# A perceiver-style network on one core: the first batch's scores and half of its first top-32 computed within the last units of the experts before it

**Trace summary.** One profiled execution on the slowest core, in us unless ns is written; L12 is line 12 of the kernel. 1 busy time (PEld: TensorE's weight loads), 2 busy tenths in 40 slices (PEclk: granted clock), 3 DMA queues, 4 the chain that ended last, 5 costly groups with the idle time before them and its releaser, 6 DMA issues. The chain is left out here.

```text
span 2235.8 us, 29982 instructions
## 1 busy us (share of the span) xinstructions
PE 2108.4 (94%) x11788; PEld 1407.2 (63%) x11788; DVE 965.3 (43%) x1954; ACT 694.4 (31%) x1386; POOL 485.8 (22%) x531
## 2 busy tenths in 40 slices
PE   7989999999999998999999998888889987999998
PEld 3545555555555544688888874344446645999998
DVE  6555656656556502520000007999942045421210
ACT  2435545545455411320110104455423113111111
POOL 0000000000000001179889813322223011000010
PEclk9999999999999999999999999899999997999999
DMA  6101222221212243288888766444250121565652
GB/s 224 44 21 48 73 75 54 75 86 40 80 45 72 72 135 123 65 334 316 323 317 319 309 226 216 144 142 133 89 204 20 44 92 67 218 251 208 264 197 82
DMA packets 130803, 326.85 MB, mean 146 GB/s; under 512 B 39605, under 2 KB 88789, under 8 KB 111466
## 3 DMA queue, kind: packets, MB, share of 16 engines
q1 hardware_dynamic: 98664, 295.17, 36.5%
q10 hardware_dynamic: 29298, 21.19, 3.0%
q0 software_dynamic: 2704, 8.59, 1.1%
HBM read 302.89 MB, written 20.91 MB: 145 GB/s over the span
## 5 line engine op out<-in xcount | busy, mean ns | idle before, releaser
L939 PE MATMUL r_bank<-a_xn,a_probs_T 128*128 128x384 f32 (+1 forms) x832 | 304.4, 492 | 5.0 <-ACT a_mixed L689 5.0
L868 PE MATMUL a_sc<-a_wk_centred,a_ctx_T 128*128 128x512 f32 x624 | 287.7, 597 | 2.3 <-DVE a_keys L484 2.3
L939 PEld LDWEIGHTS r_bank<-a_xn,a_probs_T 128*128 128x128 f32 (+1 forms) x832 | 149.5, 191 | 118.3 <-issue 58.2
L2108 PEld LDWEIGHTS c_gate_up<-c_h_rows,r_weights 128*128 128x128 f32 x1920 | 218.0, 192 | 7.7 <-issue 7.7
L2108 PE MATMUL c_gate_up<-c_h_rows,r_weights 128*128 128x128 f32 x1920 | 219.3, 275 | 0.0
L2023 DVE TENSOR_TENSOR c_hidden_T<-c_silu,c_gate_up 128x512 f32<-128x512 f32 x38 | 26.1, 688 | 361.2 <-PE c_gate_up L2108 361.2
L868 PEld LDWEIGHTS a_sc<-a_wk_centred,a_ctx_T 128*128 128x128 f32 x624 | 112.6, 192 | 108.9 <-issue 104.5
L2515 PE MATMUL f_ring<-f_picked_T,r_weights 128*128 128x160 f32 x1024 | 143.5, 300 | 0.0
L2530 PE MATMUL f_ring<-f_hidden,f_w 128*128 128x160 f32 x1024 | 141.4, 300 | 0.4 <-ACT f_hidden L2416 0.4
L2515 PEld LDWEIGHTS f_ring<-f_picked_T,r_weights 128*128 128x128 f32 x1024 | 139.9, 190 | 0.2
L2530 PEld LDWEIGHTS f_ring<-f_hidden,f_w 128*128 128x128 f32 x1024 | 139.3, 190 | 0.9 <-ACT f_hidden L2416 0.6
(11 more groups left out here) (541 smaller groups left out, 3302.1 us busy)
## 6 DMA issues: line engine op xcount, KB each, us to landing
r_weights<-in_L_ffn_W SPq DMA_DIRECT2D x64, 1024.0 KB, 6.7
c_w_down<-in_L_ffn_W SPq DMA_DIRECT2D x34, 1024.0 KB, 7.5
r_weights<-in_L_ffn_W SPq DMA_DIRECT2D x16, 2048.0 KB, 8.3
f_w<-in_L_ffn_W SPq DMA_DIRECT2D x16, 2048.0 KB, 8.9
a_ctx_T<-in_ctx_T SPq DMA_DIRECT2D x48, 384.0 KB, 3.6
a_xn<-in_ctx SPq DMA_DIRECT2D x24, 768.0 KB, 7.2
d_context<-in_ctx SPq DMA_DIRECT2D x8, 2304.0 KB
cd_context_T<-in_ctx_T SPq DMA_DIRECT2D x21, 768.0 KB, 11.6
```

Source lines behind the costliest of these rows:

```text
L868: last = pe.matmul(key_bank(b, t), ctx_T[:, n % AHEAD, k, cols], wk_centred[:, k, :], start=(k == 0), stop=(k == KC - 1))
L939: ins = pe.matmul(mix[:, 0:DC], probs_T[0:m, t, p * P:(p + 1) * P], xn[0:m, b % 2, t, :], start=(t == 0), stop=(t == CT - 1))
L2108: last = pe.matmul(gate_up[2 * (u % 2) + part][:, at], w_wide[:, i % WIDE_RING, k, at], h[:, k, :], start=(k == 0), stop=(k == KD - 1))
```

**Timings so far.**

| what | value |
|---|---|
| time, median of 3 runs | 2233.59 us (2233.33 to 2241.38) |
| the profiled execution | 2237.45 us, its span 2235.8 us |
| PE busy | 2108.4 us (94%) |
| PEld busy | 1407.2 us (63%) |
| DVE busy | 965.3 us (43%) |
| ACT busy | 694.4 us (31%) |
| POOL busy | 485.8 us (22%) |
| PE, DVE busy from 1250 to 1340 us | 90.00 and 6.19 us |
| PE, DVE busy from 1450 to 1500 us | 43.68 and 49.08 us, granted clock 0.88 |

**Reference program.**

```python
# third: shared expert and the two best of 8 experts
out = shared
for e in range(E_ROUTED):
    out = out + cw[..., e:e + 1] * _expert(x, Wg[e], Wu[e], Wd[e])
...
# fourth: x_text is x normalized, x_vision is 8 x 1601 x 384, H = 4 heads of 32
Q = (x_text @ Wq).reshape(Bb, Tt, H, DH)
K = (x_vision @ Wk).reshape(Bb, Gg, H, DH)
scores = jnp.einsum('bthd,bghd->bhtg', Q, K) / np.sqrt(DH).astype(np.float32)
scores = jnp.where(vision_mask[:, None, None, :], scores, -jnp.inf)
topv, topi = jax.lax.top_k(scores, K_TOP)          # K_TOP = 32
probs = jax.nn.softmax(topv, axis=-1)
attn = jnp.zeros_like(scores).at[bi, hi, ti, topi].set(probs)
attn_mean = attn.mean(axis=1)
V = x_vision @ Wv
c_t = jnp.einsum('btg,bgd->btd', attn_mean, V)
x = layernorm(x_text, g_norm_in, b_norm_in)
scale_in, shift_in = jnp.split(c_t @ W_film_in + b_film_in, 2, axis=-1)
x = x * (1.0 + mod_gate * scale_in) + mod_gate * shift_in
```

**Modification.** Scores and the pick of row 0 of the first batch are made in the last units of the experts: keys behind both parts of unit UNITS-3, the first tile's norm, turn and query there, the scores within unit UNITS-2, and two rounds of the pick in each of the last two units. The sparse attention starts with the pick of row 1, into which the norm of the other three tiles is put, and batch 1's keys come ahead of the rest of the queries. Working tensors share room with others. Small loads are issued ahead of big ones in the two causal attentions; the rotary tables are loaded a stage earlier and POOL turns heads 0 to 2 in place of 2 and 3; the capacity experts load a mask that POOL made; one load of the FiLM weights comes later and one of the experts' earlier; two activations load a table ahead.

```diff
--- before.py
+++ after.py
...
@@ -1338,18 +1337,16 @@
             return ring_out[use_of[what] % 4]
 
         SIDE_IN = 16 * (2 if rope else 3)
-        BY_POOL = (2, 3)
+        BY_POOL = (0, 1, 2)
 
         @block.sync
         def _(sp):
-            if rope:
-                sp.dma_start(cos[:], d["rope_cos"]).then_inc(side_in, 16)
-                sp.dma_start(sin[:], d["rope_sin"]).then_inc(side_in, 16)
-            else:
+            if first:
                 sp.dma_start(bias[:], d[bias_dram + "_qk"]).then_inc(side_in, 16)
                 sp.dma_start(bias_v[:], rows(d[bias_dram + "_v"])).then_inc(side_in, 16)
                 sp.dma_start(bias_o[:], rows(d[bias_dram + "_o"])).then_inc(side_in, 16)
             if first:
+                sp.wait_ge(side_in, SIDE_IN)
                 sp.dma_start(wo[:], d[wo_dram]).then_inc(o_in, 16)
             route.load(sp, d, w_route)
...
 
                     wait_full(dve, "proj", n)
-                    if n == NQK - 1:
-                        dve.wait_ge(heads_ready, 3)
-                    other = half[:, n % 2, :]
+                    other = half[:, n, :]
                     own.did(dve.stream_shuffle(other, flat(place("proj", n)), SWAP_HALVES))
-                    own.did(dve.tensor_tensor(qk_T[:, n, :], flat(place("proj", n)), cos[:], ALU.mult))
+                    own.did(dve.tensor_tensor(qk_T[:, n, :], flat(place("proj", n)), cos, ALU.mult))
                     own.wait()
                     dve.sem_inc(out("proj", n), 1)
                     if n in BY_POOL:
                         dve.sem_inc(crossed, 1)
                         continue
-                    own.did(dve.tensor_tensor(other, other, sin[:], ALU.mult))
+                    own.did(dve.tensor_tensor(other, other, sin, ALU.mult))
                     own.wait()
                     dve.tensor_tensor(qk_T[:, n, :], qk_T[:, n, :], other, ALU.add).then_inc(heads_ready, 1)
...
             if first:
+                act.wait_ge(side_in, SIDE_IN)
                 act.dma_start(wv[:], d[v_dram]).then_inc(v_in, 16)
...
             root(3)
+            act.activation(warm[:], g.eps[:], ACT.Sigmoid if first else ACT.Exp)
             put_head(3)
...
@@ -1855,6 +1855,7 @@
             sp.dma_start(bias[:], rows(d["L0_ffn_rb"])).then_inc(r_in, 16)
             sp.dma_start(table[:], rows(d["route_table"])).then_inc(table_in, 16)
 
+            load_down(sp, 0, 0)
             sp.wait_ge(zeroed, 1)
             sp.dma_start(g.dispatch_dram.rearrange("(n p) d -> p n d", p=P),
...
             sp.wait_ge(keys_in, keys.load(sp, d, keys_in))
+            lead.next_context_on_sync(sp, d, keys)
...
             ss.on_gpsimd(pool)
+            lead.clear_on_gpsimd(pool, g)
             for i in range(2):
                 pool.wait_ge(y_stored[i], 16 * (ROUTED // 2 + (ROUTED % 2 if i == 0 else 0)))
...
+            lead.mask_on_gpsimd(pool)
...
+                if u == UNITS - 3:
+                    gather_tiles(range(0, 1))
+                    lead.norm_on_vector(dve, g, lead_stats, lead_mv, lead_rstd)
+                    gather_tiles(range(1, NT))
+                if u == UNITS - 2:
+                    lead.pick_on_vector(dve, 0, range(0, 2))
                 if u == UNITS - 1:
-                    for t in range(NT):
-                        for k in range(TOP):
-                            dve.wait_ge(gathered[t * TOP + k], 16)
-                            own.did(dve.scalar_tensor_tensor(out=g.x[:, t, :], in0=picked[:, t * TOP + k, :],
-                                                             scalar=share[:, k, t:t + 1], in1=g.x[:, t, :],
-                                                             op0=ALU.mult, op1=ALU.add))
-                            own.wait()
+                    lead.pick_on_vector(dve, 0, range(2, 4))
                 for t in front + back:
                     if last_unit[t] + 1 == u:
...
                         act.dma_start(g.y_dram[j * P:(j + 1) * P, :], y_rows[:, j % 2, :]).then_inc(y_stored[j % 2], 16)
+                if u == UNITS - 4:
+                    lead.loads_on_scalar(act, d)
+                if u == UNITS - 3:
+                    lead.put_keys(act, g, lead_k_T, range(4))
+                    lead.root_on_scalar(act, g, lead_mv, lead_rstd)
+                    lead.put_turned(act, g)
+                    lead.put_queries(act, g)
+                    lead.put_scores(act, g, 0)
+                if u == UNITS - 2:
+                    for c in (1, 2, 3):
+                        lead.put_scores(act, g, c)
...
         def _(pe):
@@ -2103,11 +2127,18 @@
                     for f in range(KD):
                         if (u, part, f) == (0, 1, 2):
                             count_chosen()
+                        if u == UNITS - 2 and (part, f) in LEAD_SCORES:
+                            lead.scores_on_tensor(pe, g, lead_k_T, LEAD_SCORES.index((part, f)))
                         at = slice(f * P, (f + 1) * P)
                         for k in range(KD):
                             last = pe.matmul(gate_up[2 * (u % 2) + part][:, at], w_wide[:, i % WIDE_RING, k, at],
                                              h[:, k, :], start=(k == 0), stop=(k == KD - 1))
                     last.then_inc(wide_done if part else gate_full, 1)
+                    if (u, part) == (UNITS - 3, 0):
+                        lead.keys_on_tensor(pe, g, keys, keys_in, (rows_out, ROUTED), (0, 1))
+                    if (u, part) == (UNITS - 3, 1):
+                        lead.keys_on_tensor(pe, g, keys, keys_in, (rows_out, ROUTED), (2, 3))
+                        lead.turn_on_tensor(pe, g)
 
             def turn_rows(t):
                 j = t - FRONT
@@ -2140,8 +2171,12 @@
             for u in range(UNITS + 1):
                 if u < UNITS:
                     wide(u)
+                if u == UNITS - 2:
+                    lead.scores_on_tensor(pe, g, lead_k_T, 3)
                 if u:
                     down(u - 1)
+                if u == UNITS - 3:
+                    lead.query_on_tensor(pe, g)
...
+            sp.dma_start(earlier[:], d["earlier_tokens"]).then_inc(earlier_in, 16)
             sp.dma_start(g.dispatch_dram[0:TOK, :].rearrange("(t p) d -> p t d", p=P), g.hn[:]).then_inc(hn_stored, 16)
...
-            pool.memset(earlier[:], 1.0).then_inc(pool_own, 1)
-            pool.wait_ge(pool_own, 2)
-            pool.affine_select(out=earlier[:], in_=earlier[:], compare_op=ALU.is_gt, fill=0.0, base=0,
-                               pattern=[[P, NT], [-1, TOK]], channel_multiplier=1).then_inc(pool_own, 1)
             pool.wait_ge(hn_stored, 16)
...
             dve.wait_ge(r_in, 48)
-            dve.wait_ge(pool_own, 3)
+            dve.wait_ge(earlier_in, 16)
...
 
-            sp.dma_start(wq[:], d["L1_xattn_Wq"]).then_inc(wq_in, 16)
-            sp.wait_ge(mask8_ready, 1)
-            for r in range(2):
-                sp.dma_start(mask8[r * SEQ:r * SEQ + NB, :], d["mask_ctx1"]).then_inc(mask_in, 16)
-            load_turned(1)
             load_context(0)
             early.load(sp, d)
             films.load(sp, d)
@@ -2864,6 +2885,8 @@
...
             for b in range(1, NB):
                 load_context(b)
+                if b == 1:
+                    films.load_out(sp, d)
                 if b + 3 < NB:
                     load_turned(b + 3)
...
             def to_shares(b, r):
                 pool.wait_ge(exped, 2 * b + r + 1)
-                sc = scores[:, b % KEEP, r, :]
+                sc = lead.scores[:, r, :] if b == 0 else scores[:, b % KEEP, r, :]
                 pool.tensor_tensor(sc, sc, left[:, r, :], ALU.subtract).then_inc(probs_ready, 1)
...
-            measure(0)
...
-            dve.wait_ge(norm.normed, NT)
-            second.stats_on_vector(dve, g.hn)
+            def norm_rest():
+                for t in range(1, NT):
+                    measure(t)
+                dve.wait_ge(norm.own, NT - 1)
+                for t in range(1, NT):
+                    dve.bn_aggr(norm.mv[:, t, :], norm.stats[:, t, :]).then_inc(norm.measured, 1)
+                dve.wait_ge(norm.rooted, 1)
+                dve.reciprocal(norm.rstd[:, 1:NT], norm.rstd[:, 1:NT]).then_inc(norm.inverted, 1)
+                dve.wait_ge(norm.inverted, 1)
+                for t in range(1, NT):
+                    normalize(t)
+                dve.wait_ge(norm.normed, NT - 1)
+
...
             for b in range(NB):
-                pick(b, 0, (lambda: invert(b - 1)) if b else lambda: None)
+                if b == 0:
+                    dve.sem_inc(picked, 1)
+                    pick(0, 1, norm_rest)
+                    second.stats_on_vector(dve, g.hn)
+                    continue
+                pick(b, 0, lambda: invert(b - 1))
                 pick(b, 1, (lambda: last_shares(0)) if b == NB - 1 else lambda: None)
...
-            root(slice(0, 1), 1)
-            put_keys(0, (0,))
-            put_normed(0)
-            root(slice(1, NT), NT)
```

(145 more changed lines are left out.)

170 lines of the change are left out of this document (135 added, 35 removed).

**After the run.** Run time went up by 0.51%.

The changed kernel took 2251.56 us (median of 8 runs, 2249.46 to 2253.96) against 2241.02 us (8 runs, 2233.33 to 2243.76) for the kernel before, which was timed again beside it. The ratio is 1.0051, 95% interval 1.004 to 1.0062: 10.5 us slower. The profiled execution of the changed kernel has a span of 2251.4 us, with 961.0 us of DVE and 2111.8 us of PE in it. Executions of the same code differ by some us (the last down product of the experts starts at 1348.44 in the profile of the kernel before, and at 1354.47 in one of a kernel that differs from it only behind that point), so where a few us matter lengths are taken from a common point inside a stage.

The account below looks back on a forecast made before the run. It took PE as the limit in the last expert units, then DVE in the sparse attention; 15 us lost, less 2 for later waits and 9 for side parts, gave +4 us: 2238 us, between 2222 and 2250.

Parts of the forecast that it names:

- DVE's stop: At batch 1's first overwrite in sparse attention: DVE idles some 23 us for POOL's subtraction, turning the gain into 15 us lost.
- the PE work in the experts: Last expert units: 15.6 us of added PE work plus 1 to 3 us of waits move the stage border from 1358 to 1375.5.
- the credit for the side parts: Waits at rotary tables and heads (5.5 and 3.5 us) and token mask (part of 7.7), plus small loads first: 9 us go.
- DVE's saving: Start of the sparse attention: lead-in of 16.2 us and one pick of 14.6 us removed, together 30.8 us of DVE time.
- The prediction's other way: Film input begins as early after the border as before: 5 us DVE saving stands, side gains reach 12 us, 2217 us.
- its later waits: DVE's later waits on ACT for its totals in the sparse attention, 6.3 us: perhaps 2 us go.

**Why the prediction was right in its mechanism and too small in its size.**

**The main cause, and that is settled:** moving the first batch's scores and half of its first top-32 into the experts made the kernel 10.5 us slower because in the sparse attention DVE then stands still for 23.61 us, where it had waited 3.60 us. POOL has to subtract batch 0's exponentials before DVE may overwrite their row in batch 1; in POOL's queue this stands behind 21.5 us of film input, and the change put the second norm, which the film input needs, behind a whole pick on DVE. With POOL's two subtractions put ahead of the film input, and nothing else altered, the changed kernel took 2233.76 us in place of 2251.56, 0.9972 of the kernel before and no longer slower. The same edit in the kernel before did nothing (ratio 1.0002).

**DVE's stop: right.** The prediction said that DVE would stand idle for some 23 us, because POOL's first subtraction stands behind the film input and that behind the second norm; it was 23.6. It said that the second norm would be done 23.7 us after the stage's start; it was done 23.7 us after it (1403.42 less 1379.76). The Trainium skill, in "Perfetto Trace Analysis", section "Per-engine timelines", says that ACT, DVE and GPSIMD execute as strict FIFOs; the trace agrees: POOL's first subtraction starts at 1425.26, though ACT had finished its second exponential of that row near 1408.3. Putting the norm ahead of the pick instead shortened the same chain by 8.5 us and the time by 9.5.

**The first step that failed: the PE work in the experts, 3.8 us too small.** The prediction added keys, turn, query and scores to a stage that PE limits, 15.6 us of work with 1 to 3 us of waits, and moved the border between the experts and the sparse attention by 17.3 us. Work and waits came as said, 15.6 and 2.9 us, and PE limits the stage: making the first batch's keys twice in the experts added 8.4 us of PE work and moved the border by 8.2. But DVE's first work of the sparse attention begins at 1379.76 in place of 1358.22, and as PE was 0.4 us late ahead of the early keys, the change moved it by 21.1 us. Two terms were put at nothing. The down product right behind PE's wait for the norm took 5.30 us in place of 3.60, with a granted clock of 0.57 from 1339 to 1343 us, where it was 1.00 from 947 to 1358 us in the kernel before. And the end of the stage grew by 1.5 us: DVE adds the last down product to x only behind the early pick's last round, 8.3 us after that product starts and not 7.2, and then waits 1.74 us at the border and not 1.33.

**The second step that failed: the credit for the side parts.** These are the edits besides the early scores and pick: small loads first, rotary tables earlier and more heads on POOL, a loaded token mask, tables loaded ahead. "By my estimate 9 us of these waits go" was too much. Alone they make the kernel 5.4 us faster (ratio 0.9976). The wait at the rotary heads fell by 3.5 us, from 5.5. The wait of 3.5 us that the prediction also put down to the rotary parts stands in the first causal attention, where DVE waited for its small biases; with the small loads first it went, and the stretch up to the experts became 5.1 us shorter. The experts gave 2.4 us of that back: PE comes early and waits 3.09 us for the routed rows, and its work right behind that wait ran at a granted clock of 0.57 and took 1.6 us longer. The token mask brought nothing. POOL had made it in 3.7 us; its load lands 7.8 us after its issue, DVE waits 4.8 us of that, and the two waits of PE there went from 10.6 to 10.8 us.

**The gain that was cancelled.** DVE's saving, a lead-in of 16.2 us and a pick of 14.6 us less the norm put into the next pick, was seen rightly as nearly equal to the border's delay: DVE reached batch 1 only 0.9 us earlier than before. The prediction's other way, in which 5 us of that saving stand and the kernel takes 2217 us, did not come even with the stop shortened to 6.75 us: the changed kernel with POOL's subtractions first (ratio 0.9972 to the kernel before) is no faster than the side parts alone (0.9976, 0.9967 to 0.9986).

**The sum.** Forecast was 4 us slower, 2238 us: 15 us lost by DVE's stop, 2 us of its later waits and 9 us of side parts won back, with a range of 2222 to 2250 us and a chance of 0.25 for more than 0.5% slower. Counted from the down product ahead of the early keys (1316.70 and 1317.14), DVE goes on 18.6 us later than before (1428.92 and 1409.85), and the last MAX8 of the stage starts 17.0 us later, so the later waits won 1.6. Less 5.4 for the side parts that is 11.6 us; the comparison gave 10.5, with 9 to 14 by its interval. Of the 7.6 us between 4 and 11.6, 3.6 come from the border, 3.6 from the side parts and 0.4 from the later waits; both steps erred to the same side, so nothing made up for either. That the time left the range by only 1.6 us has a part of chance in it: the kernel before, timed again beside the changed one, took 2241.02 us and not 2233.59, and the ratio of 1.0051 on 2233.59 gives 2245 us. The slowdown itself, 10.5 us, is more than twice the forecast 4.

**What to carry to other kernels.**

Work that is moved ahead to feed the limiting engine sooner must be followed through to the next buffer that engine overwrites: who frees it, what stands ahead of that in the freeing engine's queue, and what that waits for. Here one long block on POOL, the least busy engine, ahead of a short subtraction, cost 17.8 us. And work put into a stage that another engine limits costs at least its full length: 31 us of DVE time saved for 21 us at the end of the experts and a norm moved into the next pick came out even.

**What the runs showed of the hardware that I had not expected.**

A two-input subtraction of 128x1601 takes POOL 3.0 to 3.6 us. DVE makes the last one in two parts:

```profile
L2904 POOL TENSOR_TENSOR d_scores<-d_scores,d_left x15: 3019/3587/3607, 1406.2 to 1619.4; 128x1601 f32<-128x1601 f32 x15
...
L3013 DVE TENSOR_TENSOR d_scores<-d_scores,d_left x2: 894/994/1093, 1633.2 to 1634.7; 128x896 f32<-128x896 f32 x1, 128x705 f32<-128x705 f32 x1
```

That is 1.99 us together (kernel before; min, median and max in ns, first and last start), so POOL needs 1.5 to 1.8 times as long. The Trainium skill, in "GPSIMD Engine Reference", section "Elementwise — side-by-side cycle accounting", gives a ratio of 1.96 for a two-input add of 2048 float32 columns; the traces here show less.

A short wait of PE cost more than its length. Behind the wait of 2.70 us for the norm of the first tile PE's next down product took 1.7 us longer, and behind the wait of 3.09 us for the routed rows the next wide part took 1.6 us longer, each with a granted clock of 0.57 over 4 us. Between 978 and 1339 us, where PE was busy for 358.30 of 361 us, the changed kernel had a clock of 1.00. No run took such a wait away by itself, so that the wait brings the lower clock is read from the order of the two and not tested.

An instruction of DVE ran slower beside POOL. In the kernel before, a two-input one on 128x256 took 2.04 us (from 1895.60) while POOL selected the token mask (1895.45 to 1897.37); in the changed kernel, without that work of POOL, the same instruction took 0.42 us.

I had expected work added in front of a wait to shorten it. With the early keys made twice PE still waited 2.70 us for the first tile's norm, exactly as with the keys made once, because ACT makes the root of that norm behind its copies of the same keys; DVE waited 5.2 us for ACT there, where it had waited 0.75 us in the changed kernel.
